# A sparse message layer: rows split over column ranges as virtual rows, short lists with packed overflow, weights built by ScalarE

**Profile.** The page is one execution under the profiler, slowest core; times in us unless marked ns, Lnnn a source line. Parts: engine busy times, 40 slices in busy tenths (PEclk is TensorE's granted clock), DMA queues, the critical chain, the costliest instruction groups (busy, mean ns, idle before and its releaser), DMA issues.

```text
span 182.0 us, 1970 instructions
## 1 busy us (share of the span) xinstructions
PE 104.8 (58%) x442; PEld 67.2 (37%) x442; DVE 151.2 (83%) x394; ACT 85.3 (47%) x99; POOL 114.2 (63%) x109
## 2 busy tenths in 40 slices
PE   0899035000004699789899897479664992807420
PEld 0793013000004699411111111179664771705410
DVE  6599999999989999799999999799384866674642
ACT  2268443344300182778878876044415423526340
POOL 3005777777774887777777777787778778720000
PEclk9999755555555559955555555556998598555555
DMA  5979998322111501121211221210121131220000
GB/s 140 312 231 359 375 376 324 102 80 58 57 44 43 172 29 43 31 59 47 54 58 43 58 58 43 61 29 29 43 58 32 43 101 33 53 74 0 29 0 23
DMA packets 9902, 17.31 MB, mean 95 GB/s; under 512 B 2039, under 2 KB 6796, under 8 KB 9894
## 3 DMA queue, kind: packets, MB, share of 16 engines
q1 hardware_dynamic: 6154, 9.67, 15.1%
q0 software_dynamic: 3376, 7.32, 13.9%
q10 hardware_dynamic: 364, 0.23, 0.6%
HBM read 15.80 MB, written 1.41 MB: 95 GB/s over the span
## 4 chain that ended last, share of the span: by engine, by line
DVE 27%; ACT 16%; issue 7%; PE 5%; DVEq 1%; ACTq 0%
ACT msg L400 8%; DVE adj_sb L713 6%; DVE msg L685 6%; DVE g L723 6%; PE aggp L933 3%; ACT g L378 3%; DVE stats L738 2%; DVE y L758 1%; DVE y L772 1%; DVE y L766 1%; ACT sd L423 1%; PE work_ps L942 1%; DVE mv L740 1%; DVE d_rows L754 1%; ACT d_rows L416 1%
## 5 line engine op out<-in xcount | busy, mean ns | idle before, releaser
L325 POOL DMA_INDIRECT g<-d_table,top_j x101 | 111.3, 1102 | 43.3 <-issue 29.9
L933 PE MATMUL aggp<-adj_sb,g 128*128 128x128 f32 x202 | 33.9, 343 | 18.3 <-ACT g L378 18.3
L933 PEld LDWEIGHTS aggp<-adj_sb,g 128*128 128x128 f32 x202 | 32.2, 253 | 20.2 <-ACT g L378 20.2
L685 DVE SCALAR_TENSOR_TENSOR msg<-msg,work_ps 128x452 f32<-128x452 f32 (+1 forms) x66 | 36.9, 622 | 2.4 <-PE work_ps L906 1.2
L906 PE MATMUL work_ps<-part,sel 128*128 128x452 bf16 (+1 forms) x66 | 33.0, 539 | 5.3 <-DVE msg L685 3.9
L400 ACT ACTIVATE msg<-dT,sTh 128x1354 f32<-128x1354 f32 x22 | 31.2, 1424 | 7.4 <-DVE msg L685 7.3
L378 ACT ACTIVATE g<-g 128x896 f32<-128x896 f32 (+3 forms) x17 | 14.1, 836 | 29.7 <-DVE g L723 29.6
L359 ACT ACTIVATE msg<-adj_sb 128x1354 f32<-128x1354 f32 x11 | 14.6, 1330 | 18.2 <-DVE adj_sb L529 18.2
L906 PEld LDWEIGHTS work_ps<-part,sel 128*128 x66 | 6.8, 104 | 31.3 <-DVE msg L685 16.8
L535 DVE MAX8 top_w<-adj_sb 128x8 f32<-128x1356 f32 (+5 forms) x15 | 17.8, 1194 | 0.4
L543 DVE FIND_INDEX8 top_j<-top_w,adj_sb 128x8 uint32<-128x1356 f32 (+5 forms) x15 | 17.8, 1189 | 0.0
(11 more groups left out here) (126 smaller groups left out, 138.0 us busy)
## 6 DMA issues: line engine op xcount, KB each, us to landing
adj_sb<-in_adj_dram SPq DMA_DIRECT2D x10, 677.0 KB, 6.3
g<-d_table,top_j POOLq DMA_INDIRECT x101, 2.7
xt<-in_x_dram SPq DMA_DIRECT2D x2, 256.0 KB, 4.4
d_table<-d_rows SPq DMA_DIRECT2D x2, 256.0 KB, 2.4
adj_sb<-in_adj_dram SPq DMA_DIRECT2D x1, 391.4 KB
out_dram<-y SPq DMA_DIRECT2D x1, 256.0 KB
d_table<-d_rows SPq DMA_DIRECT2D x1, 192.0 KB, 2.7
out_dram<-y SPq DMA_DIRECT2D x1, 192.0 KB
```

Of the source, the lines that this page charges most:

```text
L325: pool.indirect_dma_start(g[:, FIRST_SLOT[seg] + k, :], None, table, bass.IndirectOffsetOnAxis(top_j[:, n:n + 1], 0)).then_inc(g_in[u], 16)
L685: v.scalar_tensor_tensor(msg[:, e, lo:hi], msg[:, e, lo:hi], 1.0, work(k)[:, 0:hi - lo], ALU.mult, ALU.mult, accum_out=sum3[:, k, bass.ds( ...
L933: ins = pe.matmul(aggp[:, t * P:(t + 1) * P], g[:, n, :], diag[:, n, :], start=False, stop=(k == hi - 1), skip_group_check=True)
```

**Old kernel.**

- median of 3 runs: 185.6 us (183.33 to 186.46)
- the profiled execution: 183.78 us, span 182.0 us
- VectorE (DVE) busy: 151.2 us, 83%
- GpSimd (POOL) busy: 114.2 us, 63%
- TensorE (PE) busy: 104.8 us, 58%
- ScalarE (ACT) busy: 85.3 us, 47%
- chain that ended last, by engine: DVE 27%, ACT 16%, issue 7%, PE 5%
- mean granted TensorE clock: 0.639 of full speed

**Computes.**

```python
# x (1354, 128), adj (1354, 1354): non-negative, mostly zero, symmetric pattern, full diagonal;
# an entry (i, j) is drawn with p = 0.0014771 * w[i] * w[j], w ~ (1 + i) ** -0.5, mean 1
s = x @ msg_w[:, :D].T
d = x @ msg_w[:, D:].T
messages = gelu(s[:, None, :] + d[None, :, :] + msg_b)          # exact gelu
aggregated = einsum('ijd,ij->id', messages, adj)
new = concatenate([x, aggregated], -1) @ upd_w.T + upd_b
h = gelu(new) + x
out = layernorm(x + layernorm(h) * ln_w + ln_b)
```

**Patch.** A list now belongs to a virtual row, a pair of row and column range, and the ranges of a few rows lie side by side on the partitions: the first 8 rows have 16 ranges, the next 16 have 8, and so on to row 255. Each list gives 3 or 4 entries; where a list holds more (up to 7), the fourth or fifth to the seventh are moved, by a product with a selection matrix, to one of three packed lists of 128 places each. A row with any list of over 7 entries, or that finds no place, stays heavy. Gathers number 72. The diagonal weights, now matrices that also fold virtual rows to rows, are built by ScalarE, and the dense stage works with f32 rows and f32 products in place of three bf16 parts. The bias and `s` come from TensorE and ScalarE, `x + ln_b` moves to GpSimd, and the self entries are read by a DMA of the diagonal.

```diff
-    CUTS = [(0, 128, 448, 832, NC), (0, 384, NC)] + [(0, NC)] * (TILES - 2)
-    SLOTS_OF_TILE = [SLOTS - 1] * (TILES - 2) + [5, 5]
-    EARLY = 4
-    GROUPS = [(0, 4), (4, 7), (7, 9), (9, 10), (10, 11)]
+    LISTS = [
+        (0, 8, 3, (0, 8, 28, 56, 92, 156, 220, 268, 360, 464, 556, 652, 776, 912, 1012, 1196, N)),
+        (8, 16, 3, (0, 36, 104, 236, 384, 568, 784, 1060, N)),
+        (24, 21, 3, (0, 52, 180, 368, 628, 972, N)),
+        (45, 21, 3, (0, 68, 168, 352, 604, 896, N)),
+        (66, 31, 3, (0, 116, 332, 676, N)),
+        (97, 31, 3, (0, 140, 392, 812, N)),
+        (128, 64, 4, (0, 340, N)),
+        (192, 64, 4, (0, 368, N)),
+    ] + [(t * P, P, 4, (0, NC)) for t in range(2, TILES)]
+    PACKS = [(0, IN_TILE0, 0, P), (IN_TILE0, SPLIT + 2, P, 4 * P), (SPLIT + 2, V, 4 * P, NP)]
+    GROUPS = [(0, 4), (4, 7), (7, 9), (9, 11)]
...
+            sp.wait_ge(adj0_pad, 1)
+            def load_split(v):
+                for b in range(M[v]):
+                    lo, hi = CUTS[v][b], CUTS[v][b + 1]
+                    sp.dma_start(adj_of(v)[b * R[v]:(b + 1) * R[v], 0:hi - lo],
+                                 adj[R0[v]:R0[v] + R[v], lo:hi]).then_inc(adj_in[v], 16)
+            for v in range(IN_TILE0):
+                load_split(v)
+            sp.wait_ge(adj1_pad, 2)
+            for v in range(IN_TILE0, SPLIT):
+                load_split(v)
             for k in range(BANKS):
                 sp.wait_ge(d_ready, k + 1)
                 sp.dma_start(table[a * P:b * P, :].rearrange("(t p) d -> p t d", p=P),
                              d_rows[:, a:b, :]).then_inc(table_out, 16)
...
-            gather(0, HEAVY_AT)
+            gather(0, BEFORE_DENSE)
             pool.wait_ge(chunks_ready, 1)
...
-                pool.indirect_dma_start(arow[:, :], None, adj,
+                pool.indirect_dma_start(arow[0:CHUNK, :], None, adj,
                                         bass.IndirectOffsetOnAxis(row_ix[:, 0:1], 0)).then_inc(arow_in, 16)
-            gather(HEAVY_AT, len(PIECES))
+            gather(BEFORE_DENSE, len(PIECES))
...
+            def weights(first, last):
+                for p in range(first, last):
...
+                    for k in range(COUNT[p]):
+                        ins = nc.scalar.activation(w_of(p, k), unit, ACT.Copy, scale=w8[:, lo + k:lo + k + 1])
+                    ins.then_inc(w_ready, 1)
...
-                v.tensor_tensor(diag_w[:, t, 0:w], own, ident[:, 0:w], ALU.mult)
-                v.scalar_tensor_tensor(own, ident[:, 0:w], 0.0, own, ALU.is_equal, ALU.mult).then_inc(diag_taken, 1)
+                v.tensor_tensor(own, own, not_ident[0:rows, 0:w], ALU.mult).then_inc(diag_taken, 1)
...
-            def diags(first, last):
-                for seg in range(first, last):
-                    n = SLOTS_OF_SEG[seg]
-                    v.tensor_tensor(diag[:, FIRST_SLOT[seg]:FIRST_SLOT[seg] + n, :], ...
+            def flag_mids(f):
+                a, b = FLAGS[f]
+                link(v.tensor_tensor(worst[:, a:b], pay[:, a:b, WCOL + LAST], below_zero[:, a:b], ALU.max))
+                link(v.tensor_scalar(light0[:, a:b], worst[:, a:b], 0.0, None, ALU.is_le))
+                v.scalar_tensor_tensor(mid[:, a:b], pay[:, a:b, WCOL + K[a]], 0.0, light0[:, a:b],
+                                       ALU.is_gt, ALU.mult).then_inc(mid_ready, 1)
...
+            largest(0)
+            for n in range(IN_TILE0):
+                scan(n)
...
+            flag_mids(0)
+            scan(6)
...
+            flag_ranks(0)
+            scan(7)
+            flag_rows(0)
+            adds(0, 1)
+            scan(8)
+            flag_back(0)
+            flag_lists(0)
+            adds(1, 2)
...
+            scan(16)
+            flag_mids(3)
+            adds(9, 10)
+            flag_ranks(3)
+            flag_lists(3)
...
-                    v.tensor_copy(part[:, :], arow[:, :]).then_inc(parts_ready, 1)
-                    v.wait_ge(parts_ready, base + 1)
-                    v.tensor_tensor(arow[:, :], arow[:, :], part[:, :], ALU.subtract).then_inc(parts_ready, 1)
...
-                                pe.matmul(work(k)[:, 0:hi - lo], sel[:, bass.ds(r, 1)].broadcast_to([P, P]),
-                                          part[:, lo:hi], start=True, stop=True).then_inc(row_ps[k], 1)
+                                pe.matmul(work(k)[:, 0:hi - lo], one_row[:, e, :],
+                                          arow[0:CHUNK, lo:hi], start=True, stop=True).then_inc(row_ps[k], 1)
...
             def slots(first, last):
                 for p in range(first, last):
-                    for k in range(lo, hi):
-                        ins = pe.matmul(aggp[:, t * P:(t + 1) * P], g[:, n, :], diag[:, n, :],
-                                        start=False, stop=(k == hi - 1), skip_group_check=True)
+                    for k in range(COUNT[p]):
+                        for a in range(lo, hi, BANK):
+                            b = min(a + BANK, hi)
+                            ins = pe.matmul(aggp[:, a:b], g[:, FIRST_SLOT[p] + k, :], w_of(p, k)[:, a - lo:b - lo],
+                                            start=False, stop=(k == COUNT[p] - 1), skip_group_check=True)
...
             heavy_rows()
-            slots(EARLY, GROUP_END[0])
+            for k in range(1, len(GROUPS)):
+                new_start(k)
+            slots(FIRST_PACK + 2, FIRST_PACK + 3)
             new_end(0)
```

More of the change, by code:

```diff
@@ new lines, in layer @@
+    V = len(LISTS)
+    SPLIT = sum(len(cuts) > 2 for _, _, _, cuts in LISTS)
+    IN_TILE0 = sum(r0 < P for r0, _, _, _ in LISTS)
+    R0 = [r0 for r0, _, _, _ in LISTS]
+    R = [rows for _, rows, _, _ in LISTS]
+    K = [k for _, _, k, _ in LISTS]
+    CUTS = [cuts for _, _, _, cuts in LISTS]
+    M = [len(cuts) - 1 for cuts in CUTS]
+    TILE = [r0 // P for r0 in R0]
+    WIDTH = [max(hi - lo for lo, hi in zip(c[:-1], c[1:])) for c in CUTS]
+    WIDTH_AT = [sum(WIDTH[:v]) for v in range(IN_TILE0 + 1)]
@@ new lines, in layer @@
+    WIDTH1 = max(WIDTH[IN_TILE0:SPLIT])
+    SIZES = sorted(set(R[:SPLIT]))
+    SIZE_AT = {r: sum(SIZES[:SIZES.index(r)]) for r in SIZES}
+    PARTS_OF = {R[v]: M[v] for v in range(SPLIT)}
+    MAX_M = max(M)
+    PACKS = [(0, IN_TILE0, 0, P), (IN_TILE0, SPLIT + 2, P, 4 * P), (SPLIT + 2, V, 4 * P, NP)]
+    PK = [K[a] for a, _, _, _ in PACKS]
+    FLAGS = [(0, IN_TILE0), (IN_TILE0, SPLIT + 2), (SPLIT + 2, SPLIT + 5), (SPLIT + 5, V)]
+    LINKS = [(0, IN_TILE0), (IN_TILE0, SPLIT)]
+    PACK_OF_FLAGS = [0, 1, 2, 2]
@@ new lines, in layer @@
+    LAST = SLOTS - 1
+    PIECES = ([("list", v) for v in range(SPLIT + 2)] + [("pack", c) for c in range(len(PACKS))]
+              + [("list", v) for v in range(SPLIT + 2, V)])
+    FIRST_PACK = SPLIT + 2
+    BEFORE_DENSE = FIRST_PACK + 2
+    COUNT = [K[n] if kind == "list" else LAST - PK[n] for kind, n in PIECES]
+    FIRST_SLOT = [sum(COUNT[:p]) for p in range(len(PIECES) + 1)]
+    LANDED = [16 * sum(COUNT[p % STREAMS:p + 1:STREAMS]) for p in range(len(PIECES))]
+    W_AT = [sum(K[u] * R[u] for u in range(v)) for v in range(SPLIT + 1)]
@@ new lines, in layer @@
+        top_j = sb("top_j", [P, V * SLOTS], U32)
+        below_zero = sb("below_zero", [P, V], F32)
+        worst = sb("worst", [P, V], F32)
+        light0 = sb("light0", [P, V], F32)
+        light = sb("light", [P, V], F32)
+        mid = sb("mid", [P, V], BF16)
+        rank = sb("rank", [P, V], F32)
+        packed = sb("packed", [P, V], F32)
+        dropped = sb("dropped", [P, SPLIT], BF16)
+        row_out = sb("row_out", [P, len(LINKS)], F32)
+        pick = sb("pick", [P, max(b - a for a, b, _, _ in PACKS), P], F32)
@@ new lines, in layer @@
+        pack = sb("pack", [P, len(PACKS), PAY], F32)
+        pack_j = sb("pack_j", [P, len(PACKS) * SLOTS], U32)
+        pack_node = sb("pack_node", [P, NP], F32)
+        g = sb("g", [P, FIRST_SLOT[len(PIECES)], D], F32)
+        w_split = sb("w_split", [P, W_AT[SPLIT]], F32)
+        w_pack = sb("w_pack", [P, sum((LAST - PK[c]) * (PACKS[c][3] - PACKS[c][2]) for c in range(2))], F32)
+        flat = adj_sb[:, :, :].rearrange("p t n -> p (t n)")
+        at = sum(K[SPLIT:]) * P
+        W_FLAT = (0, at)
@@ L184, in new_bank, with adj_of, w_of, s_row @@
             return work((k + 3) % 4)
+        def adj_of(v):
+            if v < IN_TILE0:
+                return adj0[:, WIDTH_AT[v]:WIDTH_AT[v + 1]]
+            if v < SPLIT:
+                return adj1[:, v - IN_TILE0, 0:WIDTH[v]]
+            return adj_sb[:, v - SPLIT, :]
+        def w_of(p, k):
+            kind, n = PIECES[p]
+            if kind == "list" and n < SPLIT:
+                return w_split[:, W_AT[n] + k * R[n]:W_AT[n] + (k + 1) * R[n]]
+            if kind == "list":
+                slot = (n - SPLIT) * K[SPLIT] + k
+                return flat[:, slot * P:(slot + 1) * P]
+            lo, hi = PACKS[n][2], PACKS[n][3]
+            first = sum((LAST - PK[c]) * (PACKS[c][3] - PACKS[c][2]) for c in range(n)) if n < 2 else 0
```

(156 more changed lines are left out.)

798 lines of the change are left out of this document (441 added, 357 removed).

**Effect.** The change made the kernel slower. Its median of 4 runs is 204.9 us (202.52 to 206.73), against 186.0 us before on the same chips; the ratio is 1.10, 95% interval 1.07 to 1.13. The forecast was 164 us. Executions of one kernel differ by up to a few per cent, whatever the change: the ratios here are of the faster ones, the trace after comes from a slower one (205.92 us, the one before 183.78), and where medians spread widely the lowest times are given beside them.

What follows compares the result with a forecast made beforehand. Two chains were taken to bind: VectorE, busy 83% of the span, and GpSimd's gather queue. From 185.6 us: dense start +8, dense stage -14, bf16 splitting -6, later stretches -10, about 164 us, range 150 to 181.

Steps and rivals of the forecast that it cites:

- The start of the dense stage, forecast 8 us later: Before the dense rows: later gathers, more of them ahead, and flag steps in the scans start this stage some 8 us later.
- the delay through GpSimd's gathers: In GpSimd's queue: stores leave at about 23 instead of 10.70 us, so gathers start about 12 us late.
- The dense stage, forecast 14 us shorter: Dense rows: about 9 left of 22, each limited by TensorE, so 39 becomes 25 us, minus 14.
- The price of a row: Dense stage: three f32 products of 452 columns per row, about 2.5 us at the high clock, against 1.79 us before.
- the number of rows: Dense stage: finer column ranges and packed overflow leave about 9 of 22 rows, estimated from the degrees.
- The bf16 splitting, forecast to give 6 us: Before and after the dense stage: splitting into bf16 parts goes, minus 6 us.
- The stretches behind the dense stage, forecast 10 us shorter: After the dense stage: diagonals leave VectorE, additions shrink by 5 to 6, other work gives back about 7: minus 10 us.
- a slower kernel of about 204 us: Dense stage: TensorE stays at 1.2 GHz, 12 rows at 5.5 us take 66 us; slower by over 2% had chance 0.08.

**Why the prediction was wrong.**

The forecast was 185.6 + 8 - 14 - 6 - 10 = 164 us, and the kernel took 204.9. The main cause of the loss is that the stage which scans the lists and finds the dense rows now ends 48.6 us later, at 106.3 us of the span instead of 57.7, while the 20 dense rows that it saves are worth only 29.5 us (38.9 to 9.4). The first number has three parts, read from the two traces: VectorE's first scan starts 8.7 us later, it is busy for 18.2 us more in the stage, and idle for 21.7 us more. Everything else adds 3.0 us, to 22.1 us, the growth of the traced span (the medians are 18.9 us apart).

**The start of the dense stage, forecast 8 us later, came 48.6 us later (the row index at 106.3 instead of 57.7 us): this is the step that failed.** I had seen that 48 small loads stand ahead of the table stores (24.0 us measured, 20 meant, stores at 27.83 us) and had counted the delay through GpSimd's gathers, with nothing in the sum for VectorE's added work and waits. But GpSimd was not the limit: it stood idle for 14.27 us before the dense rows' gather. The limit was VectorE and what it waits for, and I had not added up its stage at all. That sum could have been made from the diff. In the change, between the first scan and the row index, the scans take 40.2 us (35.6 before); the additions, 6.0 us, now lie here for the lists gathered by then, while before they began after the index; the selection matrices for the packed lists take 4.9 us, the offsets 2.8 us, and the flags of four rounds some more.

**The idle part came from loads of 21 and 31 rows and from a chain through three other engines.** Loads of 31 rows moved one packet at a time, at 24 GB/s. The kernel before with one tile loaded in pieces of 31 rows instead of 128 at once took 206.9 instead of 185.0 us, VectorE waiting 21.3 us for it. The kernel before with 48 loads of 4 and 8 rows lost 10 us; how much of that is the number of issues and how much the few rows of each was not separated. With the small loads spread over two queues, earlier table stores and the offsets off the way to the first scan, the kernel took 223.7 us (at the lowest 212.1) with 21 and 31 rows and 204.4 us (201.4) with 20 and 32 rows. Yet the loads are not the whole: with 20 and 32 rows alone, the load waits were gone and VectorE stood 11.4 us at the copy of the transposed update weights, behind a block of TensorE's products that started 7.8 us earlier but took 13.8 instead of 9.4 us, at a granted clock of 0.56 instead of 0.85; the row index came only 4.6 us earlier. With 20 and 32 rows, both changes of the head, and three lists scanned ahead of that wait, the row index was at 95.9 us, still 38.2 us later than before, with VectorE busy for 65.4 of the 85.3 us of the stage. What these edits won back is about 10 of the 48.6 us; the best kernel of the study, with the same edits and the change's own lists loaded in 16 rows and the rest, took 198.5 us. The added work of VectorE stayed in every run, and none took it away by itself: that it is 18.2 us is read from busy time and was not tried, and about as much idle time (18.5 us) was left unmended.

**The dense stage, forecast 14 us shorter, got 29.5 us shorter.** The mechanism was right: fewer rows, each limited by TensorE. The price of a row was too low (2.5 us forecast at the high clock; 4.0 us measured in the change, from 8.0 us for two), and the number of rows too high: about nine estimated from mean degrees, two measured. The clock did not stay high: in the change the granted clock was 0.77 in the first 4 us of the dense products and 0.50, that is 1.2 GHz, in the next 4, though TensorE was busy for 4.00 and 3.25 us of them. In the kernel with lists of 20 and 32 rows, and four dense rows, each further one cost 4.2 us, against the 1.79 us of a bf16 row before. So an f32 row is the dearer one; the change with bf16 rows was not run.

**The bf16 splitting, forecast to give 6 us, gave nothing.** From the row index to the first dense product it was 17.7 us before and 18.7 after. The splitting on VectorE went (busy 16.99 to 3.31 us), but the chain of the stretch runs elsewhere now: the `s` of the dense rows, 11 f32 products (22 records) that hold TensorE for 4.65 us; then ScalarE with weights for the packed lists (2.49 and 2.80 us), gelu, and TensorE's packed and self products (4.57 and 2.45 us). This is the chain of work after, in that stretch (start us, us, what):

```profile
106.39 4.65 PE small L1147 x22
...
111.44 2.49 ACT w_pack L518 x6
113.93 2.80 ACT adj_sb L518 x3
...
117.30 4.57 PE aggp L1192 x14
121.86 2.45 PE aggp L1208 x22
```

**The stretches behind the dense stage, forecast 10 us shorter, got 2.0 us longer.** From the dense rows' sums to the first group's sum it is 3.4 us more: TensorE is busy for 19.16 of 19.20 us, with the f32 product that spreads the dense sums (5.06 us), the update products of three groups ahead of their need (about 7.5 us) and the packed list of 896 columns (6.85 us). In the tail VectorE's work fell by 6.1 us (30.34 to 24.28) and the time by 1.4: each group is a chain of addition, gelu, products, copy, update product, gelu and norm, and a diagonal matrix less on VectorE removes work that ran beside the others' links; this is my reading of the two totals, and no run tried it. I had taken VectorE's busy time for its share of the path.

**The forecast named a slower kernel of about 204 us, and it came out at 204.9 for another reason.** That case had 12 dense rows at 5.5 us. Two were left; the time agrees by accident, and the mechanism was another.

**What to carry to other kernels.**

Choose the row counts of loads with their rate in view: pieces of 31 rows moved at 24 to 28 GB/s, one tile loaded so cost 22 us, and the table stores issued behind it left at 22.8 instead of 10.7 us. When a change splits work finer to save a later stage, add up the busy time and the waits of the engine that runs the earlier stage, up to the point where the later one is released, before you count the saving. And before you mend one wait of several, look at what stands behind it: with the load waits gone, the next wait grew from 7.0 to 11.4 us, and TensorE did the work behind it at a lower clock (0.56 instead of 0.85).

**What the runs showed of the hardware that was not expected.**

- A load of 31 rows moved at 24 GB/s in the change and 28 GB/s in the kernel before with pieces of 31 rows (means of 4 and 10 us), where tiles of 128 rows ran at 375 GB/s. The packets took 6.6% and 6.8% of 16 engines' time, about one engine's. With lists of 20 and 32 rows the same 4 us, in which loads of 64 rows were under way too, ran at 112 GB/s in the mean. The Trainium skill's rule (DMA: Bandwidth & Descriptors, "Why a DMA increments its semaphore by 16 and not by 1") gives one engine for 31 rows and 16 for 32, and the trace agrees for the 31 rows; no row shows how many engines a load of 32 rows used.
- Issuing 48 loads from one queue took 16.17 us with 4 and 8 rows, 20.27 us with 8 to 64 rows among them 20 and 32, and 24.00 us with 21 and 31, single ones up to 2.9 us. The rate of the loads does not explain this order by itself, and the runs leave its cause open.
- A load of 31 rows, issued on a second queue, landed 10.7 us later (44.7 against 34.0 us) when large loads were issued soon after it.
- The Trainium skill, DMA: Bandwidth & Descriptors, Rules for kernel authors, says that spreading loads over several issuing engines doesn't help, since they run on the same DMA engines, and only saves issue time. The run is in line with it, though it moved the stores ahead of some loads too: the stores left 12.9 us earlier, and the kernel took 214.1 instead of 204.9 us.
- The same 40 TensorE records took 9.39 us at a granted clock of 0.85 in the change and 13.78 us at 0.56 with lists of 20 and 32 rows. TensorE had stood idle for longer before the faster one (14.7 against 6.3 us).
